# Down products of the expert tiles as three float32r products, and gathers that leave out empty places

## What was changed

Each down product becomes three float32r products. The second matrix is split by ScalarE into a high part (a copy rounded to float32r) and by VectorE into a low part (the rest); h is split in two by VectorE. The first operand's high part meets both parts of the second, its low part meets the high one. Silu now goes to `sg` in both layers. The parts of w2 lie over the weights of the shared expert and beside the context's parts, so ScalarE waits for the shared expert's last product ahead of the tiles of layer 0. Layer 0 now marks empty places with a number out of bounds, as layer 1 did, and its gathers leave them out; `xg` is zeroed once.

```diff
             def gather(z):   # GpSimd, both layers
-                    if L.gated: ... bounds_check=T - 1, oob_is_err=False ...
-                    else:
-                        pool.indirect_dma_start(
-                            out=xg[:, z, :], out_offset=None, in_=L.xrows,
-                            in_offset=bass.IndirectOffsetOnAxis(ap=idcur[:, z:z + 1], axis=0)).then_inc(L.s.gathered[z], 16)
+                    pool.indirect_dma_start(
+                        out=xg[:, z, :], out_offset=None, in_=L.xrows,
+                        in_offset=bass.IndirectOffsetOnAxis(ap=idcur[:, z:z + 1], axis=0),
+                        bounds_check=T - 1, oob_is_err=False).then_inc(L.s.gathered[z], 16)
...
             def tiles(L):    # ScalarE
                     for z in range(2):
+                        act.wait_ge(L.s.w2[z], 32 * (i + 1))
+                        for j in range(2):
+                            act.activation(w2hi[:, z, j * D:(j + 1) * D], w2[:, z, j * D:(j + 1) * D], ACT.Copy).then_inc(L.s.w2_high, 1)
+                        act.activation(w2lhi[0:96, z, :], w2l[:, z, :], ACT.Copy).then_inc(L.s.w2_high, 1)
                         act.wait_ge(L.s.up_done, FREE + 2 * i + z + 1)
-                        if L.gated:
-                            act.wait_ge(L.s.h_ready, FREE + 2 * i)
-                        else:
-                            act.wait_ge(L.s.down_done, FREE + 2 * i)
-                        dst = sg if L.gated else hT
-                        act.activation(dst[:, z, 0:2 * P], bank[2 + z][:, 0:2 * P], ACT.Silu)
-                        act.activation(dst[0:96, z, 2 * P:3 * P], bank[2 + z][0:96, 2 * P:3 * P], ACT.Silu).then_inc(
-                            L.s.sil_ready if L.gated else L.s.h_ready, 1)
+                        act.wait_ge(L.s.down_done, FREE + 2 * i)
+                        act.activation(sg[:, z, 0:2 * P], bank[2 + z][:, 0:2 * P], ACT.Silu)
+                        act.activation(sg[0:96, z, 2 * P:3 * P], bank[2 + z][0:96, 2 * P:3 * P], ACT.Silu).then_inc(L.s.sil_ready, 1)
...
             def tiles(L):    # TensorE
                     for z in range(2):
-                        pe.wait_ge(L.s.h_ready, FREE + 2 * i + z + 1)
-                        pe.wait_ge(L.s.w2[z], 32 * (i + 1))
+                        pe.wait_ge(L.s.h_ready, 2 * i + z + 1)
+                        pe.wait_ge(L.s.w2_split, 6 * i + 3 * z + 3)
                         pe.wait_ge(L.s.y_copied, FREE + 2 * i)
                         for j, (c0, w) in enumerate(ICH):
-                            rhs = w2[0:w, z, j * D:(j + 1) * D] if j < 2 else w2l[:, z, :]
-                            last = pe.matmul(bank[4 + z], hT[0:w, z, j * P:(j + 1) * P], rhs, start=(j == 0), stop=(j == 2))
+                            high = w2hi[0:w, z, j * D:(j + 1) * D] if j < 2 else w2lhi[0:w, z, :]
+                            low = w2lo[0:w, z, j * D:(j + 1) * D] if j < 2 else w2llo[0:w, z, :]
+                            for n, (h, w2p) in enumerate(((hhi, high), (hhi, low), (hlo, high))):
+                                last = pe.matmul(bank[4 + z], h[0:w, z, j * P:(j + 1) * P], w2p,
+                                                 start=(j + n == 0), stop=(j == 2 and n == PARTS - 1))
...
             def tiles(L):    # VectorE
                 with dve.Fori(0, pairs(dve, L)) as i:
+                    for z in range(2):
+                        for j in range(3):
+                            hi, lo, raw = ...
+                            dve.wait_ge(L.s.w2_high, 6 * i + 3 * z + j + 1)
+                            dve.tensor_tensor(lo, raw, hi.bitcast(F32), ALU.subtract).then_inc(L.s.w2_split, 1)
+                        if L.gated and z: ...
+                        dve.wait_ge(L.s.sil_ready, 2 * i + z + 1)
+                        if L.gated: ...
+                        dve.tensor_copy(hhi[:, z, 0:2 * P], sg[:, z, 0:2 * P])
+                        dve.tensor_copy(hhi[0:96, z, 2 * P:3 * P], sg[0:96, z, 2 * P:3 * P]).then_inc(L.s.h_high, 1)
+                        dve.wait_ge(L.s.h_high, 2 * i + z + 1)
+                        dve.tensor_tensor(hlo[:, z, 0:2 * P], sg[:, z, 0:2 * P], hhi[:, z, 0:2 * P].bitcast(F32), ALU.subtract)
+                        dve.tensor_tensor(hlo[0:96, z, 2 * P:3 * P], sg[0:96, z, 2 * P:3 * P],
+                                          hhi[0:96, z, 2 * P:3 * P].bitcast(F32), ALU.subtract).then_inc(L.s.h_ready, 1)
                     for z in range(2):
                         dve.wait_ge(L.s.up_done, FREE + 2 * i + z + 1)
...
             def take_ids(L): # VectorE
+                    dve.memset(xg, 0.0)   # layer 0
```

More of the change, by code:

```diff
@@ L89, in __init__ @@
         self.rows_stored = sem("rows_stored")
-        self.sil_ready = sem("sil_ready") if gated else None
+        self.h_exact = sem("h_exact") if gated else None
+        self.h_high = sem("h_high")
+        self.sil_ready = sem("sil_ready")
+        self.w2_high = sem("w2_high")
+        self.w2_split = sem("w2_split")
         self.up_done = sem("up_done")
@@ L251, in build @@
             clo[1] = parts(part_ctx, "clo_odd", [P, DC, ME])
+            parts(part_ctx, "before_w2", [P, 2 * 2 * DC * I - 2 * DC * ME])
+            w2lo = parts(part_ctx, "w2lo", [P, 2, 2 * D])
+            w2llo = parts(part_ctx, "w2llo", [P, 2, D])
         words_w = 2 * 2 * DC * I + 2 * 2 * D + 2 * D
@@ L259, in build @@
             chi[0] = parts(part_ctx, "chi_even", [P, DC, ME])
+            w2hi = parts(part_ctx, "w2hi", [P, 2, 2 * D])
+            w2lhi = parts(part_ctx, "w2lhi", [P, 2, D])
         words_s = DC * 2 * SH + len(SCH) * D
@@ L357, in build @@
         ctxT0 = area_w.again().take(P, Z * DC * M).rearrange("p (z c m) -> p z c m", z=Z, c=DC)
+        with ExitStack() as part_ctx:
+            parts(part_ctx, "before_h", [P, 3 * 2 * D])
+            hhi = parts(part_ctx, "hhi", [P, 2, 3 * P])
+            hlo = parts(part_ctx, "hlo", [P, 2, 3 * P])
         area_t = Area(sb("area_t", [P, 3 * 2 * D + 2 * 2 * 3 * P]))
@@ L363, in build @@
         ysb = area_t.take(P, 2 * D).rearrange("p (z d) -> p z d", z=2)
-        hT = area_t.take(P, 2 * 3 * P).rearrange("p (z d) -> p z d", z=2)
+        area_t.take(P, 2 * 3 * P)
         sg = area_t.take(P, 2 * 3 * P).rearrange("p (z d) -> p z d", z=2)
@@ L613, in scatter_ids @@
                             out=idtab, out_offset=bass.IndirectOffsetOnAxis(ap=L.rowi[:, c:c + 1], axis=0),
-                            in_=tokid[0:S, b:b + 1], in_offset=None).then_inc(s.ids_scattered, 16)
+                            in_=awayid[0:S, b:b + 1], in_offset=None).then_inc(s.ids_scattered, 16)
             def gather_tiles(L):
@@ L621, in gather @@
                     alone(pool)
-                    if L.gated:
-                        pool.indirect_dma_start(
-                            out=xg[:, z, :], out_offset=None, in_=L.xrows,
-                            in_offset=bass.IndirectOffsetOnAxis(ap=idcur[:, z:z + 1], axis=0),
-                            bounds_check=T - 1, oob_is_err=False).then_inc(L.s.gathered[z], 16)
-                    else:
-                        pool.indirect_dma_start(
-                            out=xg[:, z, :], out_offset=None, in_=L.xrows,
-                            in_offset=bass.IndirectOffsetOnAxis(ap=idcur[:, z:z + 1], axis=0)).then_inc(L.s.gathered[z], 16)
+                    pool.indirect_dma_start(
+                        out=xg[:, z, :], out_offset=None, in_=L.xrows,
+                        in_offset=bass.IndirectOffsetOnAxis(ap=idcur[:, z:z + 1], axis=0),
+                        bounds_check=T - 1, oob_is_err=False).then_inc(L.s.gathered[z], 16)
                 for z in range(2):
@@ L723, in _ @@
                 act.nop().then_inc(sem, FREE_DMA)
-            for sem in (L0.s.h_ready, L0.s.y_copied, L1.s.y_copied, s.out_free):
+            for sem in (L0.s.y_copied, L1.s.y_copied, s.out_free):
                 act.nop().then_inc(sem, FREE)
@@ L806, in _ @@
             act.dma_start(ctxT1[0][:, :, 0:M], a["ctxT"][0]).then_inc(s.ctxT1[0], 16)
+            act.wait_ge(s.shared_ps, FREE + B)
             tiles(L0)
@@ L1287, in _ @@
             done = step.done
-            for sem in (s.hs_ready, s.shared_added, L1.s.h_ready):
+            for sem in (s.hs_ready, s.shared_added):
                 dve.nop().then_inc(sem, FREE)
@@ L1381, in take_ids @@
                 dve.wait_ge(routing.ids_ps, L.n + 1)
-                dve.memset(L.ids[:, L.NT:], NOBODY if L.gated else 0)
+                dve.memset(L.ids[:, L.NT:], NOBODY)
                 if L.gated:
                     dve.tensor_copy(wslot[:], bank[7][:, L.NT:2 * L.NT])
-                    last = dve.tensor_scalar(L.ids[:, 0:L.NT], bank[7][:, 0:L.NT], -1.0, float(NOBODY), ALU.mult, ALU.add)
                 else:
-                    last = dve.tensor_copy(L.ids[:, 0:L.NT], bank[7][:, 0:L.NT])
-                last.then_inc(routing.ids_ready, 1)
+                    dve.memset(xg, 0.0)
```

(20 more changed lines are left out.)

## The computation

```python
# layer 0: 64 experts, 6 per token, I = 352
h = jax.nn.silu(jnp.einsum('th,eih->tei', x, experts_w1))
y = jnp.einsum('tei,ehi->teh', h, experts_w2)
routed_out = jnp.einsum('teh,te->th', y, combine)
# layer 1: 8 experts, one per token, I = 352
act = silu(einsum('th,eih->eti', x, gate_w)) * einsum('th,eih->eti', x, up_w)
out_e = jnp.einsum('eti,ehi->eth', act, down_w)
out = jnp.einsum('eth,te->th', out_e, combine)
```

## Baseline

| what | before |
|---|---|
| time, median of 3 | 1112.75 us (1104.76 to 1123.13) |
| the profiled execution | 1115.73 us, its span 1113.8 us |
| granted TensorE clock, whole span | 0.937 of full speed |
| busy: TensorE / VectorE / ScalarE / GpSimd | 986.3 / 413.6 / 277.3 / 279.4 us |
| 400 to 500 us (tiles of layer 0): TensorE busy | 100.00 us, clock 1.00 |
| 400 to 500 us: DMA | 0.99 busy, 346 GB/s |
| 400 to 500 us: VectorE / ScalarE busy | 13.54 / 20.00 us |
| 1050 to 1080 us (tiles of layer 1): TensorE busy | 28.93 of 30 us, DMA 0.87 busy |

### Its profile

The page is one execution under the profiler, slowest core; times in us unless marked ns, Lnnn a source line. Parts: engine busy times, 40 slices in busy tenths (PEclk is TensorE's granted clock), DMA queues, the critical chain, the costliest instruction groups (busy, mean ns, idle before and its releaser), DMA issues.

```text
span 1113.8 us, 17618 instructions
## 1 busy us (share of the span) xinstructions
PE 986.3 (89%) x6073; PEld 700.6 (63%) x6073; DVE 413.6 (37%) x950; ACT 277.3 (25%) x680; POOL 279.4 (25%) x326
## 2 busy tenths in 40 slices
PE   3876789998999999999999986999999998639886
PEld 2434433436777767677777765777777776428664
DVE  3533571332111111111111116587778776452121
ACT  1211100011122212222122212555555555301100
POOL 1100037511111111121211155453334400002322
PEclk8987899999999999999999998999999999659898
DMA  8653927016999999999999972212231304116780
GB/s 223 183 172 114 380 111 218 0 57 216 333 349 339 343 349 345 347 349 352 341 351 341 338 227 83 76 53 63 77 95 51 87 26 157 34 32 219 264 310 12
DMA packets 75473, 223.26 MB, mean 200 GB/s; under 512 B 11161, under 2 KB 15597, under 8 KB 74920
## 3 DMA queue, kind: packets, MB, share of 16 engines
q1 hardware_dynamic: 48716, 163.98, 43.3%
q0 software_dynamic: 13696, 35.43, 10.4%
q10 hardware_dynamic: 13020, 23.31, 5.8%
HBM read 187.99 MB, written 37.56 MB: 203 GB/s over the span
## 4 chain that ended last, share of the span: by engine, by line
PE 60%; DMA 11%; DVE 8%; POOL 8%; issue 7%; SPq 3%; ACT 2%; POOLq 0%; DVEq 0%; ACTq 0%
PE ps L960 19%; PE ps L970 17%; PE ps L889 5%; PE ps L1022 5%; PE ps L1081 4%; DMA area_w<-in_ctxT 3%; POOL area_t L672 3%; PE ps L1103 3%; DMA area_h<-x3rows,outcur 3%; DMA xrows<-xn 2%; SPq L503 2%; PE ps L1110 2%; POOL clo_odd L689 2%; DMA area_q<-in_ctxT 1%; DMA out<-area_h,outcur 1%
## 5 line engine op out<-in xcount | busy, mean ns | idle before, releaser
L960 PE MATMUL ps<-area_t,area_w 128*128 128x128 f32 (+1 forms) x2160 | 253.0, 279 | 7.4 <-DVE area_t L1398 7.4
L960 PEld LDWEIGHTS ps<-area_t,area_w 128*128 128x128 f32 (+1 forms) x2160 | 248.2, 187 | 8.5 <-issue 8.5
L970 PE MATMUL ps<-area_w,area_t 128*128 128x512 f32 (+1 forms) x480 | 219.5, 593 | 0.2 <-issue 0.2
L1398 DVE COPY area_t<-ps 128x512 f32<-128x512 f32 x84 | 58.0, 691 | 353.8 <-PE ps L889 353.7
L628 POOL DMA_INDIRECT area_t<-xrows,idcur x72 | 69.1, 959 | 366.3 <-DVE idcur L1400 329.4
L970 PEld LDWEIGHTS ps<-area_w,area_t 128*128 128x128 f32 (+1 forms) x480 | 85.1, 191 | 77.0 <-issue 76.9
L747 ACT ACTIVATE area_t<-ps 128x256 f32<-128x256 f32 x80 | 30.7, 384 | 207.1 <-PE ps L960 207.0
L1022 PE MATMUL ps<-area_h,area_s 128*128 128x448 f32 (+1 forms) x192 | 78.2, 563 | 4.1 <-DVE area_h L1537 3.8
L753 ACT ACTIVATE area_t<-ps 128x512 f32<-128x512 f32 x70 | 41.8, 597 | 156.5 <-PE ps L970 156.5
L601 POOL TENSOR_TENSOR rstd<-veps,neghalf 112x1 f32<-112x1 f32 x32 | 20.5, 640 | 215.8 <-DVE veps L1297 161.8
L889 PEld LDWEIGHTS ps<-ident,area_t 128*128 128x128 f32 x336 | 42.3, 142 | 51.0 <-issue 45.6
(11 more groups left out here) (236 smaller groups left out, 1198.9 us busy)
## 6 DMA issues: line engine op xcount, KB each, us to landing
area_w<-in_w SPq DMA_DIRECT2D x70, 704.0 KB, 5.8
area_w<-in_w SPq DMA_DIRECT2D x70, 512.0 KB, 4.6
yrows<-area_t ACTq DMA_DIRECT2D x70, 256.0 KB, 5.8
area_w<-in_w2l SPq DMA_DIRECT2D x70, 192.0 KB, 5.8
yrows<-zeros SPq DMA_DIRECT2D x1, 10752.0 KB, 36.1
area_w<-in_ctxT SPq DMA_DIRECT2D x12, 750.0 KB, 21.8
area_w<-in_gate SPq DMA_DIRECT2D x10, 704.0 KB, 5.4
area_w<-in_up SPq DMA_DIRECT2D x10, 704.0 KB, 6.7
```

Source lines behind the costliest of these rows:

```text
L960: last = pe.matmul(bank[(2, 6)[n] + z][0:w, j * P:(j + 1) * P], w1[:, z, n, c * I + c0:c * I + c0 + w], xgT[:, z, c * P:(c + 1) * P], star ...
L970: last = pe.matmul(bank[4 + z], hT[0:w, z, j * P:(j + 1) * P], rhs, start=(j == 0), stop=(j == 2))
L1398: dve.tensor_copy(xgT[:, z, :], bank[z]).then_inc(L.s.xT_ready, 1)
```

## Timing with the edit

Run time went up by 5.3%.

The changed kernel takes 1168.25 us (median of 4, 1163.52 to 1177.69) against 1113.01 us before (1104.76 to 1123.13): a ratio of 1.0533, 95% interval 1.0425 to 1.0641. The profiled execution has a span of 1170.1 us against 1113.8.

The account below looks back on a forecast made before the run. The loop through the second matrix's single buffer was to bound layer 0, just above TensorE and DMA: 35 x 0.4 = 14 us longer, layer 1 gaining 4 us, sum 1123 us against 1113.01 before, range 1093 to 1150.

Parts of the forecast that it names:

- the loop that the prediction named: Layer 0, second matrix's one buffer: landing, copies, Silu, split of h, down stage, next issue; about 12.3 us at today's landing.
- within 2%: Whole kernel: time less than 2% from before, at 1123 us, chance 0.50; faster had 0.15, slower 0.35.
- nine float32r products ... take about 2.1 us: TensorE's down stage in layer 0: about 2.1 us against 2.6, 1.0 us a pair less, TensorE alone needing 10.35 us.
- The gathers lose a few per cent of the bytes: Layer 0's gathers leave out empty places, a few per cent of bytes; the DMA alone would need about 10.8 us.
- ScalarE copies it in three pieces, about 1.6 us: Second matrix after landing in layer 0: ScalarE's copies take about 1.6 us, and only then comes Silu, 0.65 us.
- 0.7 us to the issue of the last part and some semaphore time: Layer 0, closing terms of the second matrix's buffer loop: 0.7 us to the load's last part, plus unsized semaphore time.
- The load on the DMA eases ..., so I take a landing of 5.3 us and a pair of 11.75 us: Layer 0: longer pairs and smaller gathers cut the second matrix's landing from 5.9 to 5.3 us; 35 x 0.4 = 14 us longer.
- The stated worst case: Layer 0: the landing stays at 5.9 us, all of 35 x 0.95 us is kept, the time about 1142 us.
- Layer 1 has time for the split ... and gains about 0.9 us in each of 5 pairs: Layer 1: the split fits under its long up stage, so 5 pairs gain about 0.9 us each, 4 us.

## Review

### Why the prediction was wrong

The main cause of the measured 5% is the loop that the prediction named: the second matrix has one buffer, its load is issued behind the down stage, and the high and low parts have to be made between its landing (counted from the issue of the load's last part to the first copy) and the next down stage. With that load issued early, behind the split and not behind the down stage, and the same products and splits, the kernel took 1132.52 us in place of 1168.25, which is 36 of the 55 us lost; the steady pairs of layer 0 alone took 33 us less. The forecast of "within 2%" at 1123 us, with its range up to 1150 us, named the right loop and failed on three steps: the loop's terms were too small (12.64 us a pair, not 11.75), layer 1 was taken as a gain and became a loss, and the last pair of layer 0 was not thought of.

- *"nine float32r products ... take about 2.1 us", a pair of TensorE's work 1.0 us shorter:* nearly right. The products stand 0.23 us apart in layer 0 too; a down stage took 2.17 us in place of 2.58 from its first product to the transposes, 0.8 us a pair, so TensorE alone would need 10.5 us. It bought nothing, since in place of a gapless TensorE came one that was busy for 85 of 100 us.
- *The gathers lose a few per cent of the bytes:* right, 223.26 to 215.44 MB in all. Alone this half of the change took 1112.19 us, a ratio of 0.9999 (0.9966 to 1.0032).
- *"ScalarE copies it in three pieces, about 1.6 us", then Silu 0.65 us, the split of h 1.3 us, the products, with "0.7 us to the issue of the last part and some semaphore time":* these fixed terms add up to 6.35 us, and 6.90 was measured; this is the larger part of the pair's miss. From the first copy to the first product it took 3.84 us, not 3.55. The path there is also another: not Silu but VectorE's last subtraction lies between the copies and the split of h. In the tile at 439.68 us the copies took 1.67 us, the subtraction with the wait ahead of it 0.86, the split of h 1.07 and the step to the first product 0.24. (By the rates that the prediction names, the split of h comes to 0.9 us and not to its 1.3.) From the first product to the next issue it took 3.06 us, not 2.8: 2.17 of products and 0.9 to the issue.
- *"The load on the DMA eases ..., so I take a landing of 5.3 us and a pair of 11.75 us":* the DMA did ease, from 0.99 busy to 0.88, yet the landing averaged 5.64 us, with single ones up to 8.7. With half of the first matrix' load left out it still was 5.06 us. It varies with what is issued near it: in the changed kernel, from 300 to 650 us, the second tile's load landed in 6.3 us in the mean where it was issued less than 3.5 us behind the first tile's (8 pairs), and in 5.2 us where it was 4 us or more (11 pairs). That it follows what lies in the queues more than the mean load is a reading of these figures; no run varied the distance alone. The Trainium skill, "DMA: Bandwidth & Descriptors", section "Anatomy of one DMA", fits a DMA that GpSimd issues by a fixed 2.0 us and its bytes at 436 GB/s; for the 704 KB of both parts, which SyncE issues here, that is an estimate of 3.7 us, and no run here shows this load undisturbed.
- Together the pair is 12.64 us in place of 11.75: 0.55 us by the fixed terms and 0.34 by the landing, 34 x 0.89 = 30 us. The stated worst case, 1142 us with the landing at 5.9, went by the same fixed terms and left out the next two points, so it was too low as well.
- *"Layer 1 has time for the split ... and gains about 0.9 us in each of 5 pairs":* wrong in sign. Layer 1 took 7.8 us more, at about the same granted clock (0.88, 0.89 before). There the chain runs through a gather of the output rows, and its places are staged on VectorE behind the split of the second tile's weights. With the staging put ahead of that split, the first of these gathers was issued 11.5 us behind the start of its up stage in place of 13.6, and layer 1 took 111.2 us in place of 118.0 (110.2 before; one execution each, and two of the same layer 1 lay more than 4 us apart): work on an engine with much idle time still lay on the path.
- Not foreseen: the last pair of layer 0 takes 16.3 us in place of 11.1. GpSimd, done with its gathers, starts to split the context there, and VectorE's splits of h, which are on the path now, slow down beside it; TensorE stands still for 2.9 us ahead of the first product, 0.6 in the steady pairs. Behind that pause the granted clock is 0.50 of full speed (1.2 GHz) from 696 to 701 us: products 0.43 us apart in place of 0.23 make about 2.2 us of the 5.2.

The three misses, about 30, 12 and 5 us, make up the 47 us between 1123 us and the span of 1170.1 us.

Not settled: of the 20 us that remain with the load issued early, 9 lie in the steady pairs, where the DMA is 0.94 busy and the landing 7.3 us, and 7 in the last pair. Whether a layout with more buffers would let TensorE's 0.8 us a pair show was not tried. With the same early load and ScalarE's and VectorE's work in another order the kernel was slower again (1149.52 us), and its pairs took 11.90 us with no transfer in their chain of waits. So the additional work of ScalarE, VectorE and TensorE is no main cause of the 5%, but a limit close behind. The float32r products with the gathers of before were not run.

### What to carry to other kernels

When an operand has to be worked on between its load and its use, add landing, work and use up to the next issue of the same buffer, and compare that loop with the busy time of the limiting engine: here 12.5 us against 10.5 decided, though every engine had room. Free the buffer at its last reader, which after such a change is the work and no longer the product. Take the landing from the trace without assuming that it eases, and look for what stands behind the added work in the same engine's program.

### What the runs showed of the hardware

VectorE's operations took up to 4.8 times as long beside GpSimd's split of the context. The timeline of the last pair of layer 0, after; the first two rows are GpSimd's, the others are VectorE's high and low parts of h:

```profile
691.93 2.51 POOL L694 CAST chi_even<-area_q 128x376 fp32r<-128x376 f32 x4
...
694.41 5.74 POOL L697 TENSOR_TENSOR clo_even<-area_q,chi_even 128x376 fp32r<-128x376 f32 x4
...
698.23 1.07 DVE L1432 CAST hhi<-area_t 128x256 fp32r<-128x256 f32 x1
699.23 1.01 DVE L1433 CAST hhi<-area_t 96x128 fp32r<-96x128 f32 x1
700.26 0.43 DVE L1435 TENSOR_TENSOR hlo<-area_t,hhi 128x256 fp32r<-128x256 f32 x1
```

The casts took 0.28 and 0.21 us in the steady pairs; once GpSimd is done, at 700.15, the next operation has its usual 0.43 us. That agrees with the Trainium skill, "SBUF — State Buffer", section "Who interferes with whom": VectorE and GpSimd share a port pair that one holds for a whole instruction, and copies and casts can need it.

The gathers that leave places out moved less and kept their packets: the GpSimd queue in the profile (packets, MB, share of the 16 engines), first before:

```profile
q0 software_dynamic: 13696, 35.43, 10.4%
```

and after:

```profile
q0 software_dynamic: 13696, 27.58, 8.0%
```

Packets under 512 B rose from 11161 to 13065. The 7.85 MB that went are 4.1 KB, two rows, for each of these 1904 packets: by these counts two places that are left out still share one small packet, but do not cost their 2 KB each.
